# A fused decoder kernel: keys of the first pair one turn earlier, parameter loads reordered, unread products on TensorE in the first turns

### What is the reference?

```python
x = _layernorm(x + attn(x))            # q, k, v = x @ W_qkv + b_qkv; scores * band; layer norm with ln_w, ln_b
...
q = query @ Wq.T + bq                  # query: x after the first norm
k = key @ Wk.T + bk                    # key, value: ctx_1024
v = value @ Wv.T + bv
rel = einsum('bhqd,bhkd->bhqk', q, k) * scale
threshold = top_k(rel, 6)[0][..., -1:]
attn = softmax(where(rel < threshold, -inf, rel))
out = einsum('bhqk,bhkd->bhqd', attn, v) @ Wo.T + bo
x = _layernorm(x + out)
...
x = _layernorm(x + alpha * ffn)        # alpha = sigmoid(x . centroid of the token's expert)
```

### What was edited?

The context of pair 0 is transposed and copied at the start of turn 1 instead of its end, and its keys (product and the copy kx_t) are made in turn 1 instead of turn 2; the transposes of the four weight matrices move from the end of turn 0 into turn 1, into another bank. The loads of v_bias, ln_b and ln_w are waited for together and stand ahead of the weights; bo comes last. The parameters' transpose and copies move into turn 0. In turn 3 both units' scores stand at the head of the turn. TensorE gets 21 float32 products of the identity with itself (128x128), whose result is not read: 3 ahead of turn 0, 6 in it, 6 in turn 1 and 6 in turn 2.

```diff
                 if nth(i, 0):
+                    sp.dma_start(ln_b_sb[:], ln_b.unsqueeze(0).to_broadcast([P, D])).then_inc(ln_in, 16)
+                    sp.dma_start(ln_w_sb[:], ln_w.unsqueeze(0).to_broadcast([P, D])).then_inc(ln_in, 16)
                     for n, w in enumerate((wq, wk, wv, wo)):
                         sp.dma_start(w_raw[:, n, :], w).then_inc(xw_in, 16)
-                    sp.dma_start(ln_w_sb[:], ln_w.unsqueeze(0).to_broadcast([P, D])).then_inc(ln_in, 16)
-                    sp.dma_start(ln_b_sb[:], ln_b.unsqueeze(0).to_broadcast([P, D])).then_inc(ln_in, 16)
-                    sp.dma_start(bo_sb[:], bo.unsqueeze(0).to_broadcast([P, D])).then_inc(ln_in, 16)
+                if nth(i, 1):
+                    sp.wait_ge(wqkv_in, 16)
+                    sp.dma_start(bo_sb[:], bo.unsqueeze(0).to_broadcast([P, D])).then_inc(wqkv_in, 16)
                 if nth(i, 2):
...
             sp.dma_start(par_raw[0:EXPERTS, :], centroids).then_inc(par_in, 16)
-            sp.dma_start(v_bias[:], b_qkv[2 * D:3 * D].unsqueeze(0).to_broadcast([P, D])).then_inc(wqkv_in, 16)
+            sp.dma_start(v_bias[:], b_qkv[2 * D:3 * D].unsqueeze(0).to_broadcast([P, D])).then_inc(ln_in, 16)
             for i in range(PAIRS // 2):
...
+                def copy_context():
+
+                    after(act, k_ps, p[1])
+                    after(act, v2_ps, p[1])
+                    act.wait_ge(ct_ps, p[1] + 1)
+                    act.activation(c_t[:], bank_a[:, 0:PAIR], ACT.Copy).then_inc(ct_done, 1)
+
+                def copy_keys(pair):
+
+                    after(act, kdiag_in, KDIAG * pair)
+                    act.wait_ge(k_ps, pair + 1)
+                    for e in range(2):
+                        last = act.activation(kx_t[:, :, e, :], bank_a[:, 0:PAIR].rearrange("p (s k) -> p s k", s=4),
+                                              ACT.Identity, bias=bk_row[:, e:e + 1], scale=odd_row[:, e:e + 1])
+                    last.then_inc(kx_done, 1)
+
                 if nth(i, 1):
-                    act.wait_ge(wt_ps, 1)
-                    act.activation(w_t[:].rearrange("p a b -> p (a b)"), bank_a[:], ACT.Copy).then_inc(wt_done, 1)
-                if nth(i, 2):
-                    act.wait_ge(bk_done, 1)
+                    copy_context()
                 if on[4]:
...
                     act.activation(x2_t[:], bank_c[:, 0:PAIR], ACT.Copy).then_inc(x2t_done, 1)
-                if on[2]:
-                    after(act, kdiag_in, KDIAG * p[2])
-                    act.wait_ge(k_ps, p[2] + 1)
-                    for e in range(2):
-                        last = act.activation(kx_t[:, :, e, :], bank_a[:, 0:PAIR].rearrange("p (s k) -> p s k", s=4),
-                                              ACT.Identity, bias=bk_row[:, e:e + 1], scale=odd_row[:, e:e + 1])
-                    last.then_inc(kx_done, 1)
+                if on[2] and not nth(i, 2):
+                    copy_keys(p[2])
                 if on[4]:
...
                     deviation(0, p[1], mv[:, 0, :, 1], rstd[:, 0, :])
+                if nth(i, 1):
+                    act.wait_ge(wt_ps, 1)
+                    act.activation(w_t[:].rearrange("p a b -> p (a b)"), bank_s[:, 2, :], ACT.Copy).then_inc(wt_done, 1)
                 if on[5]:
...
                     last.then_inc(vdiag_done, 1)
+                if nth(i, 1):
+                    act.wait_ge(bk_done, 1)
+                    copy_keys(0)
                 if on[1]:
...
                     deviation(2, p[4], mv[:, 2, :, 1], rstd[:, 2, :])
-                if on[1]:
-                    after(act, k_ps, p[1])
-                    after(act, v2_ps, p[1])
-                    act.wait_ge(ct_ps, p[1] + 1)
-                    act.activation(c_t[:], bank_a[:, 0:PAIR], ACT.Copy).then_inc(ct_done, 1)
+                if on[1] and not nth(i, 1):
+                    copy_context()
             pipeline(act, turn, STAGES, PAIRS, STAGES + 1)
...
-                if nth(i, 1):
+                if nth(i, 0):
                     dve.wait_ge(par_ps, 1)
...
                     dve.tensor_scalar(bk_row[:], odd_row[:], x_bias[:, 1:2], None, ALU.mult).then_inc(bk_done, 1)
+                    dve.wait_ge(ln_in, LN_IN)
+                if nth(i, 1):
                     dve.wait_ge(s_band, 5)
-                    dve.wait_ge(ln_in, LN_IN)
                 if nth(i, 2):
+                    dve.wait_ge(wqkv_in, 32)
                     dve.wait_ge(bo_ps, 1)
...
                 if on[0]:
-                    if nth(i, 0):
-                        dve.wait_ge(wqkv_in, 32)
                     after(dve, att_ps, p[0])
...
+            def early_products(n):
+
+                for _ in range(n):
+                    nc.tensor.matmul(bank_s[:, 3, 0:P], ident[:], ident[:], start=True, stop=True)
+
+            early_products(3)
+
             def turn(i, on, odd, given):
                 p = [i - k for k in range(STAGES)]
+
+                def early(turn_no, n):
+
+                    if nth(i, turn_no):
+                        early_products(n)
...
-                if nth(i, 2):
-                    pe.wait_ge(par_done, 1)
-                    pe.wait_ge(wt_done, 1)
-                    nc.tensor.matmul(bank_c[:, 0:D], x_bias[:, 2:3].to_broadcast([P, P]), w_t[:, 3, :], start=True, stop=True)\
-                        .then_inc(bo_ps, 1)
-                if nth(i, 3):
-                    pe.wait_ge(s_half, 6)
+                def transpose_context():
+
+                    pe.wait_ge(c_arrived[1 - odd], 16 * ((p[1] >> 1) + 1))
+                    for u in range(2):
+                        last = nc.tensor.transpose(bank_a[:, P * u:P * u + P], c_in[:, 1 - odd, u, :], ident[:])
+                    last.then_inc(ct_ps, 1)
+
+                def keys(pair):
+
+                    pe.wait_ge(ct_done, pair + 1)
+                    nc.tensor.matmul(bank_a[:, 0:PAIR], w_t[:, 1, :], c_t[:], start=True, stop=True).then_inc(k_ps, 1)
+
                 if nth(i, 5):
...
                     score(0)
+                if nth(i, 3):
+                    score(1)
                 if on[5]:
...
                     fill(3)
-                if on[2]:
-                    pe.wait_ge(ct_done, p[2] + 1)
-                    nc.tensor.matmul(bank_a[:, 0:PAIR], w_t[:, 1, :], c_t[:], start=True, stop=True).then_inc(k_ps, 1)
+                if on[2] and not nth(i, 2):
+                    keys(p[2])
                 if on[1]:
...
                     last.then_inc(st_ps, 1)
+                if nth(i, 1):
+                    transpose_context()
+                    early_products(1)
                 if on[2]:
...
                     last.then_inc(x1t_ps, 1)
+                    early(2, 1)
                 if on[4]:
...
                     last.then_inc(att_ps, 1)
+                if nth(i, 1):
+                    pe.wait_ge(xw_in, 64)
+                    for n in range(4):
+                        last = nc.tensor.transpose(bank_s[:, 2, P * n:P * n + P], w_raw[:, n, :], ident[:])
+                    last.then_inc(wt_ps, 1)
                 if on[5]:
...
                     mask(0)
+                if nth(i, 3):
+                    pe.wait_ge(s_half, 6)
                 if on[3]:
...
                     nc.tensor.matmul(bank_b[:, PAIR:2 * PAIR], w_t[:, 0, :], x1_t[:], start=True, stop=True).then_inc(q_ps, 1)
-                if on[3]:
+                if on[3] and not nth(i, 3):
                     score(1)
...
                     last.then_inc(xt_ps, 1)
+                    early(0, 3)
+                    early(2, 2)
+                if nth(i, 1):
+                    early_products(3)
+                    pe.wait_ge(wt_done, 1)
+                    keys(0)
                 if on[4]:
...
                     if nth(i, 0):
-                        pe.wait_ge(wqkv_in, 32)
+                        pe.wait_ge(wqkv_in, 16)
                     for n in range(2):
...
                     last.then_inc(qk_ps, 1)
+                    if nth(i, 0):
+                        pe.wait_ge(par_in, PAR_IN)
+                        nc.tensor.transpose(bank_c[:, 0:PARAMS], par_raw[:], ident[0:PARAMS, 0:PARAMS]).then_inc(par_ps, 1)
+                    if nth(i, 1):
+                        pe.wait_ge(par_done, 1)
+                        nc.tensor.matmul(bank_c[:, 0:D], x_bias[:, 2:3].to_broadcast([P, P]), w_t[:, 3, :], start=True, stop=True)\
+                            .then_inc(bo_ps, 1)
                 if on[3]:
...
                     last.then_inc(v_ps, 1)
-                    if nth(i, 0):
-                        pe.wait_ge(par_in, PAR_IN)
-                        nc.tensor.transpose(bank_c[:, 0:PARAMS], par_raw[:], ident[0:PARAMS, 0:PARAMS]).then_inc(par_ps, 1)
-                        pe.wait_ge(xw_in, 64)
-                        for n in range(4):
-                            last = nc.tensor.transpose(bank_a[:, P * n:P * n + P], w_raw[:, n, :], ident[:])
-                        last.then_inc(wt_ps, 1)
```

(12 more changed lines are left out.)

### What does the profiler show before the change?

One profiled execution on the slowest core, in us unless ns is written; L12 is line 12 of the kernel. 1 busy time (PEld: TensorE's weight loads), 2 busy tenths in 40 slices (PEclk: granted clock), 3 DMA queues, 4 the chain that ended last, 5 costly groups with the idle time before them and its releaser, 6 DMA issues. The chain is left out here.

```text
span 392.8 us, 13106 instructions
## 1 busy us (share of the span) xinstructions
PE 335.9 (85%) x3441; PEld 244.5 (62%) x3442; DVE 314.1 (80%) x1551; ACT 255.1 (65%) x741; POOL 154.5 (39%) x363
## 2 busy tenths in 40 slices
PE   4758999999999999999999988887589989999930
PEld 3544666666666666666666645544279988888830
DVE  0458789999999999999999997764648888888860
ACT  1344767777777777777777767343238888788840
POOL 5420311413423413413413423220324676777671
PEclk9998999999999999999999999999969999999985
DMA  3121132111141332242242111000131211211100
GB/s 100 43 68 29 33 92 51 50 48 43 49 109 44 107 107 65 82 108 59 87 108 61 58 25 43 15 8 9 55 83 39 63 53 53 59 49 58 48 21 0
DMA packets 37392, 22.45 MB, mean 57 GB/s; under 512 B 5273, under 2 KB 35289, under 8 KB 37354
## 3 DMA queue, kind: packets, MB, share of 16 engines
q1 hardware_dynamic: 33892, 17.18, 17.2%
q0 software_dynamic: 2272, 4.27, 3.2%
q10 hardware_dynamic: 1190, 0.55, 0.5%
HBM read 12.37 MB, written 5.87 MB: 46 GB/s over the span
## 5 line engine op out<-in xcount | busy, mean ns | idle before, releaser
L758 DVE MAX8 top<-bank_s 128x8 f32<-128x64 f32 x512 | 70.0, 217 | 6.9 <-PE bank_s L1052 6.8
L713 ACT ACTIVATE h_t<-bank_s,par_t 128x128 f32<-128x128 f32 x156 | 42.6, 382 | 22.7 <-PE bank_s L1302 22.7
L581 ACT ACTIVATE p_t<-bank_s 128x1024 f32<-128x1024 f32 x32 | 32.8, 1024 | 36.5 <-PE bank_s L1096 36.5
L504 POOL DMA_INDIRECT slots<-rows,slot x32 | 31.7, 989 | 54.5 <-DVE slot L901 49.7
L480 POOL CAST parts<-top 128x16 bf16<-128x16 f32 x32 | 6.5, 203 | 104.7 <-DVE top L758 104.7
L540 POOL DMA_INDIRECT out<-g_out,g_tok x39 | 38.9, 998 | 22.1 <-POOL g_tok L531 10.0
L1302 PE MATMUL bank_s<-g_ln_t,w_own 128*128 128x128 f32 x312 | 40.6, 285 | 0.6 <-DVE g_ln_t L1021 0.3
L1302 PEld LDWEIGHTS bank_s<-g_ln_t,w_own 128*128 128x128 f32 x312 | 38.0, 199 | 2.3 <-issue 2.0
L764 DVE TENSOR_TENSOR out_of<-bank_s,top 128x1024 bf16<-128x1024 f32 x32 | 39.1, 1223 | 0.4
L1052 PE MATMUL bank_s<-k_diag,qx_t 64*64 64x512 f32 x256 | 35.4, 623 | 3.2 <-DMA k_diag<-kx_t 3.2
L1096 PEld LDWEIGHTS bank_s<-ident,prob 128*128 128x128 f32 x256 | 27.6, 141 | 15.9 <-ACT prob L587 15.2
(11 more groups left out here) (194 smaller groups left out, 815.2 us busy)
## 6 DMA issues: line engine op xcount, KB each, us to landing
k_diag<-kx_t SPq DMA_DIRECT2D x128, 32.0 KB, 2.0
w_sb<-in_L_ffn_w SPq DMA_DIRECT2D x16, 256.0 KB, 2.8
g_in<-slots SPq DMA_DIRECT2D x40, 66.0 KB, 1.9
x_in<-in_x SPq DMA_DIRECT2D x16, 128.0 KB, 2.6
c_in<-in_ctx SPq DMA_DIRECT2D x16, 128.0 KB, 2.1
out<-g_out,g_tok POOLq DMA_INDIRECT x39, 2.2
slots<-pad_rows SPq DMA_DIRECT2D x9, 66.0 KB, 1.9
slots<-pad_rows ACTq DMA_DIRECT2D x8, 66.0 KB, 1.8
```

What stands on the lines that cost most here:

```text
L504: pool.indirect_dma_start(out=slots[:], out_offset=bass.IndirectOffsetOnAxis(ap=slot[:, u:u + 1], axis=0), in_=rows[:, u, :], in_offset=No ...
L581: act.activation(p_t[:, u].rearrange("p j q -> p (j q)"), bank_s[:, 2 * u:2 * u + 2, :].rearrange("p b n -> p (b n)"), ACT.Copy).then_inc( ...
L713: act.activation(h_t[:, u, P * k:P * k + P], bank_s[:, u, P * k:P * k + P], ACT.Relu, bias=b1_t[:, bass.ds(own[u] * FC + k, 1)]).then_inc( ...
L758: last = dve.max(top8[:, u, h, :], bank_s[:, 2 * u + h // (HEADS // 2), SEQ * (h % (HEADS // 2)):SEQ * (h % (HEADS // 2)) + SEQ])
```

### What were the times without the change?

| | before |
|---|---|
| median of 3 runs | 393.75 us |
| the profiled execution, its time | 394.78 us |
| its span, first to last instruction | 392.8 us |
| mean granted TensorE clock | 0.972 |
| busy: TensorE, VectorE, ScalarE, GpSimd | 335.9, 314.1, 255.1, 154.5 us |
| TensorE busy, 12 to 18 us; granted clock | 4.06 of 6 us; 1.00 |
| TensorE busy, 18 to 24 us; granted clock | 4.91 of 6 us; 1.00 |
| TensorE busy, 24 to 30 us; granted clock | 2.83 of 6 us; 0.95 |
| TensorE busy, 30 to 36 us; granted clock | 5.35 of 6 us; 0.77 |
| VectorE busy, 65 to 220 us | 147.91 of 155 us |

### Did it help?

Run time went down by 1.2%.

The changed kernel takes 388.85 us (median of four runs, 387.37 to 390.05) against 393.25 us for the kernel before (392.41 to 394.45, four runs). The ratio is 0.9875, with a 95% interval from 0.9841 to 0.991, so it is faster by 3.5 to 6.3 us.

What follows compares the result with a forecast made beforehand. The prediction took pair 0's keys to bound the fill, then turn 2's end and VectorE's constants once the keys moved. The search 3.2 us earlier gave 393.75 - 3.2 = 390.5 us, range 388.9 to 392.6 us.

Steps and rivals of the forecast that it cites:

- the fill is held up by the keys of pair 0: Pipeline fill: the copy of pair 0's keys, ending at 21.30 us, leads the first scores by 7.6 us through k_diag's DMAs.
- from the first search on the gain reaches the end whole: After the fill: VectorE is nearly always busy from its first search, so the predicted 3.2 us should all reach the end.
- k_diag, in place near 25.1 us, would be earlier than can be used: Before the first scores: k_diag comes 3.8 us earlier, but turn 2 and VectorE's constants limit the gain to 3.2 us.
- The term of turns 0 to 2: Turns before the first scores: about 1 us less from the faster rate, some tenths more from the earlier parameters.
- turn 1 shrinks by about 1 us: Turn 1: if unread products bring TensorE's fast rate earlier, its group nears turn 2's 1.13 us instead of 2.08 us.
- both scores ahead in turn 3: Turn 3: placing both units' scores first gives at most some tenths of a us, since VectorE sets the pace.
- The strongest way to the other side: Turns 1 and 2: no earlier fast rate, added work grows them by 3.5 us; ends near 394.3 us; no separate chance.

### Why was the prediction right in its direction and too small?

The main cause of the gain is that the pipeline fills sooner: VectorE's first search for the largest, at which the steady run starts, begins at 23.51 instead of 30.66 us. Two things had to end earlier for that: the eight DMAs that carry the keys of pair 0 into k_diag, the block-diagonal tile that the scores read, and turns 0 to 2, whose last step, the V sum, ended at 22.19 instead of 26.65 us.

The largest single part is that the keys are made in turn 1. With the keys put back alone, the first scores waited 2.53 us for k_diag again, the first search moved from 23.51 to 26.76 us, and the kernel took 391.50 us instead of 388.85. With the keys (and what moves with them: context, weight transposes, the scores of turn 3) as the only part changed, the search came at 28.54 us and the kernel took 391.51 us against 394.28; of the three parts tried alone this was the only one with a clear gain. But the other two parts, the earlier parameters and the unread products, bring more together than the keys: without both of them the search came 5.03 us later, and with them and all the rest of the change except the keys' move the kernel took 391.50 us against 393.89 (ratio 0.9907 to 0.997).

Point by point:

- That the fill is held up by the keys of pair 0, whose copy ends 7.6 us ahead of the scores: right for the kernel before. The distance was 7.64 us there and 7.70 us with the keys put back. It was right about the first bound and not about what lay behind it.
- That from the first search on the gain reaches the end whole: shown for the pipeline, open for the time. From the first search to the cut ahead of the expert stage the traced executions took 253.84 us before and 253.49 us after, and the expert stage took 1.20 us longer. The 4.4 us between the medians (interval 3.5 to 6.3 us) are less than the fill's 7.15 us, even at the upper end. The traced pair ends 6.3 us apart in span, but the traced execution of the kernel before was 1.5 us slower than its median. The expert stage took 107.2 to 109.6 us in the eight traces whatever the fill was, which can hide a part of the difference; that it explains all of it isn't shown. Why the expert stage varies is not settled; in the traced execution of the changed kernel a stretch from 328 to 338 us had a granted clock of 0.81 to 0.85.
- That k_diag, in place near 25.1 us, would be earlier than can be used, since turn 2's own work ends nearly where it did, so that the scores begin near 25.8 us, the search near 27.5 us and the gain is 3.2 us: this is the step that failed, by its size. The term of turns 0 to 2, put at about 1 us for the faster rate and some tenths for the parameters, measured 4.46 us: turn 2 ended at 22.19 instead of 26.65 us. The keys' copy ended at 14.12 and not near 17.5 us, the search began at 23.51 us, and the fill gave 7.15 us instead of 3.2. With some tenths taken as 0.3 us, the term is 3.16 of the 3.99 us by which the search came earlier than 27.5 us. The rest is that the scores began 0.06 us before the V sum of turn 2 ended and not 0.45 us behind it, and that the search followed the scores' start by 1.38 and not by about 1.7 us, as it doesn't wait for the scores any more.
- That the time came within 1.7 us of the forecast of 390.5 us is in part luck: the fill gave 3.95 us more than was forecast, but between the medians 2.75 us less arrived than the fill gave.
- What the term missed first is the parameters. With their order and waits put back alone, the search came 2.02 us later, 25.53 us: the first products waited 1.14 us for v_bias, a bias that only VectorE's sum needs, and the band multiplication of turn 1 waited for bo, which it doesn't read. The trace of the kernel before had both waits in it, TensorE's for v_bias and GpSimd's for bo; its third line here, VectorE's band multiplication, still waited for TensorE's slower products last:

```profile
6.22 2.05 PE L1232 MATMUL bank_s<-x_t,wqkv_sb 128*128 128x256 f32 x4 [2.49 <-DMA v_bias<-in_L_attn_b_qkv]
...
11.29 0.72 POOL L513 TENSOR_TENSOR x_lnb<-x_in,ln_b_sb 128x256 f32<-128x256 f32 x1 [5.01 <-DMA bo_sb<-in_L_xattn_bo]
...
12.20 0.43 DVE L815 TENSOR_TENSOR s_t<-bank_v,band 128x256 f32<-128x256 f32 x1 [2.08 <-PE bank_v L1129]
```

  With the parameters as the only part changed, the search came 1.43 us earlier and turn 2 ended at 26.67 us, as before, since the weight transposes still stood ahead of turn 1 and the products were slow until about 21 us.
- What it missed next is the rate. The step that turn 1 shrinks by about 1 us if the unread products bring the fast rate earlier was right in mechanism: the four-product group of turn 1 (the query and key part of x times W_qkv) took 1.13 us with them alone added to the kernel before, and 2.08 us without. In the changed kernel this group took 1.03 us with and without them; what they shortened there stands ahead of it. Without them the search came 1.26 us later in the changed kernel; put alone into the kernel before they brought it 1.46 us earlier. They brought more in the changed kernel with the parameters as before: there they separate a search at 25.53 us from one at 28.54 us, 3.01 us. The times don't settle what they are worth: 388.85 and 389.01 us with and without them; a ratio of 0.9979 (0.9947 to 1.0011) when they are put in alone; and with the parameters as before, 389.88 us with them (0.982 to 0.9943 of the kernel before) and 391.51 us without (0.9891 to 0.9946).
- That both scores ahead in turn 3 give at most some tenths: the second search began 6.43 us after the first before and 6.24 us after it in the changed kernel, 0.19 us of gain, and 6.25 us in three of the other kernels with these scores moved; it wasn't tried alone.
- The strongest way to the other side, that turns 1 and 2 grow and use up what the keys gave, exists but is small. With the keys alone, at the slow rate, turn 2 ended 0.58 us later than before, not 3.5 us, and the kernel was faster all the same. The other two parts turn that growth into a gain.

TensorE's rate in numbers: in the kernel before it did nothing from 4 to 6 us and 0.68 us of work from 14 to 16 us, and the four-product group of turn 1 took 2.08 us. With the 21 unread products added to it and nothing else changed, that group took 1.13 us. In the changed kernel TensorE was busy for 2.00 of 2 us in each of the stretches from 2 to 8 us, and the group took 1.03 us. The Trainium skill says in its page "TensorE: Matmul & The Clock Gate", under "What's actually happening", that "the default state is throttled, and activity releases the throttle". The traces agree, by 2.08 us without and 1.13 us with the added activity. The same part of that page of the Trainium skill says that the number of slow products differs between runs of one kernel. Each kernel here has one trace, so no run here shows this; two kernels with the same TensorE instructions up to that point fit it: the V products of turn 0 took 0.71 us in the changed kernel and 0.95 us in the one with only its keys put back.

### What carries over to other kernels?

While a pipeline fills, write down for the first full step each thing that it waits for and when each is ready: here k_diag and the end of turn 2. Moving one of them pays down to the next one, so an estimate needs both after the change. Parts that the time doesn't show alone (ratios of 0.9979 and 0.9988 for the unread products and the parameters here) can still be worth having: with the keys already in turn 1 the two together brought the first search 5.03 us earlier. Before counting a start-up phase as fixed, look at which semaphore's last increment ends each wait, and ask whether the waiter reads that data; a load counted on a shared semaphore holds up work that doesn't read it. When the rest of the program varies by 4 us between executions, judge a change of the fill by the time at which the steady part starts.

### What was not expected of the hardware?

- TensorE's products ran at the slow rate from 3 us to about 19 us in the kernel before, while the granted clock of these stretches reads 1.00. The same group took 2.08 us at 15.65 us and 1.13 us at 23.98 us. A drop behind a later gap shows in the granted clock: TensorE did nothing from 26 to 28 us, and the granted clock then was 0.84 from 28 to 30 us, 0.50 (1.2 GHz of 2.4) from 30 to 32 us and 0.80 from 32 to 34 us.
- How soon the slow rate ended differed much between kernels that do the same work in turn 0. With the keys alone moved, TensorE was busy for 1.94, 1.25, 1.29, 1.81 and 1.32 of 2 us each from 6 to 16 us, and its group at 16.72 us still took 1.92 us. With the earlier parameters and no unread products it was busy for 1.59, 1.92, 1.44 and 1.84 of 2 us each from 4 to 12 us, and the group at 14.09 us took 1.03 us. With the earlier parameters as the only part changed, the products of turn 0 ran from 4.41 us too, and the group at 14.76 us took 2.07 us.
- The issue of the eight small DMAs into k_diag took 5.22 or 5.23 us in the four kernels without the unread products and 5.83 to 6.12 us in the four with them. In the changed kernel the longest of 15 issues (these and the next pair's first seven) took 1.49 us, the median 0.60. What lengthened it is not known, and one trace of each kernel doesn't show that the unread products do.
